# The attention stage's order laid anew on every engine, with a buffer of its own for the second norm's rows

### What is the reference?

```python
x = x + attention(layernorm(x), ctx, ctx, Wq, bq, Wk, bk, Wv, bv, Wo, bo)   # 16 heads, softmax over 120 keys
h = layernorm(x)
out = swiglu(h, shared_gate_up, shared_down)
probs = softmax(h @ gate_weight.T)
top_p, sel = top_k(probs, 2)
top_p = top_p / (sum(top_p) + 1e-8)
for e in range(8):
    out = out + cw[..., e:e + 1] * swiglu(h, experts_gate_up[e], experts_down[e])   # cw: top_p at sel, else 0
x = x + out
```

### What does the change do?

Each engine's `turn` gets another order and other distances between the pairs; the waits of TensorE's functions and the PSUM banks of the first stage's results are set to fit (their new waits are left out of the diff below). The second norm writes a tile of its own, `xn2`, from which the transpose for the router and the store of the shared rows now read; `fill_rows`, which copies it twice into `rows`, moves from GpSimd to ScalarE. The token numbers come from a table of all pairs instead of a row that is advanced in each turn. `norm1_apply` stays on GpSimd, now in the turn of its own pair. The first weight tiles and rows of the second stage are fetched inside the last turns, the zero rows behind each expert's region are halved (`TAIL`) and stored later.

```diff
 SHARED_AT = SPARE_AT + SPARE * TILE
-TAIL = 4
+TAIL = 2
 AHEAD = 3
...
 
-SHAPE_CONSTS = [P, P, P, 2, EXPERTS, EXPERTS, ROUTED_TILES, SHARED_TILES, SHARED_TILES, TAIL * ROW, 4]
+SHAPE_CONSTS = [P, P, P, 2, EXPERTS, EXPERTS, ROUTED_TILES, SHARED_TILES, SHARED_TILES, TAIL * ROW, PAIRS * 2 * TOP]
 SMALL_WEIGHTS = [D, D, D, D, D, D, EXPERTS, 2, 2, 1]
...
         ones = sb("ones", [P, P], BF16)
-        token_i = sb("token_i", [P, 4], I32)
         minus_half = sb("minus_half", [P, 2])
...
         var2, rstd2 = sb("var2", [P, 2]), sb("rstd2", [P, 2])
+        xn2 = sb("xn2", [P, 2, D])
         rows = sb("rows", [P, 2, TOP, ROW])
...
         scores, shifted = bank[0:TILES32], bank[TILES32:]
-        b_xT, b_q, b_k, b_v = bank[2], bank[2], bank[0], bank[6]
-        b_max, b_pv = (bank[5], bank[4]), (bank[5], bank[4])
-        b_heads, b_full, b_wo = bank[2], bank[3], bank[3]
-        b_n2T, b_router, b_rank = bank[5], bank[1], bank[1]
+        b_xT, b_q, b_k, b_v = bank[0], bank[3], bank[2], bank[4]
+        b_max, b_pv = (bank[7], bank[5]), (bank[5], bank[6])
+        b_heads, b_full, b_wo = bank[3], bank[0], bank[1]
+        b_n2T, b_router, b_rank = bank[5], bank[1], bank[2]
         unit_banks = ((bank[2], bank[3]), (bank[4], bank[5]), (bank[4], bank[5]), (bank[0], bank[1]))
...
                 need(sp, "xn2_done", 2 * p + 2)
-                sp.dma_start(routed[bass.ds(p * TILE + SHARED_AT, TILE), 0:D].rearrange("(h p) d -> p h d", p=P), rows[:, :, 0, 0:D])\
+                sp.dma_start(routed[bass.ds(p * TILE + SHARED_AT, TILE), 0:D].rearrange("(h p) d -> p h d", p=P), xn2[:])\
                   .then_inc(s["shared_stored"], 16)
...
             def turn(t_):
+                load_piece(t_ - 3)
+                store_piece(t_ - 4)
                 store_x1(t_ - 5)
                 load_x_again(t_ - 4)
-                store_shared(t_ - 6)
-                load_piece(t_ - 2)
-                load_ctx(t_ - 2)
-                store_piece(t_ - 2)
-                load_x(t_ - 1)
+                load_ctx(t_ - 1)
+                load_x(t_)
+                store_shared(t_ - 5)
 
...
                 turn(n)
-            for n in range(PIECES, PAIRS + DEEP):
-                turn(n)
-
-            sp.wait_ge(s["split_stored"], 16 * PIECES)
-            sp.wait_ge(s["tags_stored"], 16 * 4)
-            sp.wait_ge(s["shared_stored"], 16 * PAIRS)
-            sp.wait_ge(s["heads_ready"], 2)
 
...
 
-            load_rows(0, 0, True)
-            load_units(0, 0, range(UNITS), True)
-            load_rows(1, 1, True)
-            load_units(1, 1, range(UNITS), True)
-            load_rows(2, 2, True)
+            for n in range(PIECES, PAIRS):
+                turn(n)
+            sp.wait_ge(s["split_stored"], 16 * PIECES)
+            sp.wait_ge(s["heads_ready"], 2)
+            for n in range(PAIRS, PAIRS + DEEP):
+                if n < PAIRS + 2:
+                    load_units(n - PAIRS, n - PAIRS, range(UNITS), True)
+                if n == PAIRS + 2:
+                    sp.wait_ge(s["tags_stored"], 16 * 4)
+                    sp.wait_ge(s["shared_stored"], 16 * AHEAD)
+                    for tile in range(AHEAD):
+                        load_rows(tile, tile, True)
+                turn(n)
+            sp.wait_ge(s["shared_stored"], 16 * PAIRS)
+            for j in range(1, SLOTS):
+                tile_loads(-1, j)
             sp.wait_ge(s["tails_ready"], 1)
...
                   .then_inc(s["tails_stored"], 16)
-            for j in range(1, SLOTS):
-                tile_loads(-1, j)
             with sp.Fori(0, SHARED_TURNS) as k:
...
             sp.wait_ge(s["zeros_stored"], 16 * (SPARE + 1))
+            sp.wait_ge(s["tails_stored"], 16 * EXPERTS)
             sp.wait_ge(s["scattered"], 16 * 2 * TOP * PAIRS)
...
             sp.wait_ge(s["x1_stored"], 16 * PAIRS)
-            sp.wait_ge(s["tails_stored"], 16 * EXPERTS)
             sp.wait_ge(s["added"], 32 * TILES_B)
...
                 need(pool, "rows_filled", p)
-                need(pool, "scattered", 64 * p)
                 need_apart(pool, "rstd2_done", p + 1)
-                pool.tensor_scalar(rows[:, h, 0, 0:D], x1[:, h, :], mv2[:, h, 0:1], rstd2[:, h:h + 1], ALU.subtract, ALU.mult)\
+                pool.tensor_scalar(xn2[:, h, :], x1[:, h, :], mv2[:, h, 0:1], rstd2[:, h:h + 1], ALU.subtract, ALU.mult)\
                     .then_inc(s["xn2_done"], 1)
 
-            def fill_rows(p):
-                if not live(p):
-                    return
-                need(pool, "scattered", 64 * p)
-                need_apart(pool, "xn2_done", 2 * p + 2)
-                pool.tensor_copy(rows[:, :, 1, 0:D], rows[:, :, 0, 0:D]).then_inc(s["rows_filled"], 1)
-
             def fill_tokens(p):
...
                     return
-                need(pool, "scattered", 64 * p)
-                need_apart(pool, "tokens_filled", 2 * p)
-                pool.tensor_copy(rows[:, :, :, AT_TOKEN].bitcast(I32), token_of.rearrange("p (h n) -> p h n", n=TOP))
-                pool.tensor_copy(token_i[:], token_of).then_inc(s["tokens_filled"], 1)
-                need_apart(pool, "tokens_filled", 2 * p + 1)
-                pool.tensor_scalar(token_of, token_i[:], float(TILE), None, ALU.add).then_inc(s["tokens_filled"], 1)
+                need_apart(pool, "scattered", 64 * p)
+                pool.tensor_copy(rows[:, :, :, AT_TOKEN].bitcast(I32),
+                                 token_of[:, bass.ds(p * (2 * TOP), 2 * TOP)].rearrange("p (h n) -> p h n", n=TOP))\
+                    .then_inc(s["tokens_filled"], 1)
 
             def scatter(p, j):
...
                     return
-                if isinstance(p, int) and p == PAIRS - 1:
-                    pool.wait_ge(s["tails_stored"], 16 * EXPERTS)
-                need(pool, "rows_ready", p + 1)
-                need(pool, "weights_done", p + 1)
-                need(pool, "rows_filled", p + 1)
-                need_apart(pool, "tokens_filled", 2 * p + 2)
+                if j == 0:
+                    need(pool, "rows_filled", p + 1)
+                    need(pool, "weights_done", p + 1)
+                    need(pool, "tokens_filled", p + 1)
+                    need_apart(pool, "rows_ready", p + 1)
                 pool.indirect_dma_start(routed[:, :], bass.IndirectOffsetOnAxis(rows_i[:, j:j + 1], 0),
...
             def turn(t_):
-                norm1_apply(t_ - 1, 0)
-                norm1_apply(t_ - 1, 1)
-                fill_rows(t_ - 4)
-                split_low(t_ - 1)
-                scatter(t_ - 4, 0)
-                scatter(t_ - 4, 1)
-                scatter(t_ - 4, 2)
-                scatter(t_ - 4, 3)
+                split_low(t_ - 3)
                 var1_of(t_)
-                var2_of(t_ - 3)
                 rstd1_of(t_)
-                rstd2_of(t_ - 3)
-                norm2_apply(t_ - 3, 0)
-                norm2_apply(t_ - 3, 1)
-                fill_tokens(t_ - 3)
+                norm1_apply(t_, 0)
+                var2_of(t_ - 4)
+                rstd2_of(t_ - 4)
+                fill_tokens(t_ - 5)
+                norm2_apply(t_ - 4, 0)
+                norm2_apply(t_ - 4, 1)
+                norm1_apply(t_, 1)
+                scatter(t_ - 5, 0)
+                scatter(t_ - 5, 1)
+                scatter(t_ - 5, 2)
+                scatter(t_ - 5, 3)
 
...
 
+            def fill_rows(p):
+                if not live(p):
+                    return
+                need(act, "scattered", 64 * p)
+                need(act, "xn2_done", 2 * p + 2)
+                act.activation(rows[:, :, :, 0:D], xn2[:].unsqueeze(2).broadcast_to([P, 2, TOP, D]), ACT.Copy)\
+                   .then_inc(s["rows_filled"], 1)
+
             def logits_out(p):
...
             def turn(t_):
-                xT_out(t_ - 1)
-                top_exp(t_ - 4)
-                k_out(t_ - 1, 0, 0)
                 k_out(t_ - 1, 0, 1)
...
                 k_out(t_ - 1, 1, 1)
-                q_out(t_ - 1, 0)
-                q_out(t_ - 1, 1)
                 exps(t_ - 2, 1, 0)
                 exps(t_ - 2, 1, 1)
+                top_exp(t_ - 5)
                 exps(t_ - 2, 1, 2)
-                split_high(t_)
+                fill_rows(t_ - 5)
                 exps(t_ - 2, 1, 3)
                 oT_out(t_ - 2, 0)
+                o_fullT_out(t_ - 3)
+                oT_out(t_ - 2, 1)
                 v_out(t_ - 1)
-                oT_out(t_ - 2, 1)
+                xn2T_out(t_ - 4)
+                split_high(t_ - 2)
                 exps(t_ - 1, 0, 0)
                 exps(t_ - 1, 0, 1)
-                xn2T_out(t_ - 3)
+                xT_out(t_)
                 exps(t_ - 1, 0, 2)
                 exps(t_ - 1, 0, 3)
-                logits_out(t_ - 3)
-                o_fullT_out(t_ - 2)
+                logits_out(t_ - 4)
+                q_out(t_, 0)
+                q_out(t_, 1)
+                k_out(t_, 0, 0)
 
...
             def next_row_of(p):
...
                     return
```

(183 more changed lines are left out.)

50 lines of the change are left out of this document (21 added, 29 removed).

### Where does the old version spend its time?

How to read it: one execution, slowest core, us unless ns; L and a number is a source line. 1 busy time by engine, 2 the same in 40 slices (tenths; PEclk the granted TensorE clock), 3 DMA queues, 4 the chain that set the end, 5 groups by cost and what they waited for, 6 DMA issues and landing times.

```text
span 1664.0 us, 45942 instructions
## 1 busy us (share of the span) xinstructions
PE 1430.8 (86%) x14603; PEld 1332.4 (80%) x14604; DVE 747.6 (45%) x2161; ACT 620.1 (37%) x1355; POOL 675.1 (41%) x752
## 2 busy tenths in 40 slices
PE   6777774777777876499999999999999999999997
PEld 4655553655555665499999999999999999999996
DVE  4555552555555664334434443434444444444442
ACT  4544442444444553122333333333333333333331
POOL 3455553555555454133333233333333333333233
PEclk9988886888887988699999999999999999999999
DMA  3343437223332221688777878877878878787875
GB/s 108 101 122 116 124 114 89 91 91 91 91 91 91 65 60 39 162 220 252 236 247 241 242 231 254 247 235 236 252 233 247 247 237 254 231 258 227 254 224 136
DMA packets 192018, 294.81 MB, mean 177 GB/s; under 512 B 25823, under 2 KB 130010, under 8 KB 191962
## 3 DMA queue, kind: packets, MB, share of 16 engines
q1 hardware_dynamic: 158202, 272.04, 51.2%
q0 software_dynamic: 33760, 22.04, 8.7%
HBM read 242.72 MB, written 51.36 MB: 177 GB/s over the span
## 4 chain that ended last, share of the span: by engine, by line
PE 56%; DMA 4%; issue 3%; SPq 1%; POOL 1%; DVE 1%; ACT 1%; POOLq 0%; DVEq 0%; ACTq 0%
PE bank L1022 55%; DMA out_rows<-weighted,rows_in 1%; DMA w_tile<-split_weights 1%; PE bank L1342 1%; DMA routed_rows<-rows,rows_i 1%; POOL routed_rows L451 1%; ACT probsT L556 0%; POOL rows L422 0%; SPq L354 0%; SPq L331 0%; PE bank L1254 0%; SPq L355 0%; POOLq L95 0%; POOLq L78 0%; DVE max_cols L700 0%
## 5 line engine op out<-in xcount | busy, mean ns | idle before, releaser
L1022 PE MATMUL bank<-x_high,w_tile 128*128 128x256 f32 x3090 | 573.7, 287 | 9.8 <-DMA w_tile<-split_weights 4.4
L500 POOL DMA_INDIRECT out_rows<-weighted,rows_in x206 | 320.7, 1557 | 618.0 <-DMA out_rows<-weighted,rows_in 322.2
L1022 PEld LDWEIGHTS bank<-x_high,w_tile 128*128 128x128 f32 x3090 | 483.0, 193 | 11.9 <-issue 5.9
L1022 PE MATMUL bank<-x_low,w_tile 128*128 128x256 f32 x1545 | 438.6, 284 | 0.0
L1022 PE MATMUL bank<-down_weights,hidden_unit 128*128 x3296 | 385.2, 275 | 1.7 <-DVE hidden_unit L978 1.7
L1022 PEld LDWEIGHTS bank<-down_weights,hidden_unit 128*128 128x128 f32 x3296 | 377.6, 192 | 1.9 <-issue 1.9
L975 DVE TENSOR_TENSOR hidden_unit<-bank,silu_unit 128x512 f32<-128x512 f32 x309 | 213.6, 691 | 269.6 <-ACT silu_unit L648 269.6
L1022 PEld LDWEIGHTS bank<-x_low,w_tile 128*128 128x128 f32 x1545 | 297.7, 193 | 0.0
L648 ACT ACTIVATE silu_unit<-bank 128x512 f32<-128x512 f32 x309 | 184.5, 597 | 282.0 <-PE bank L1022 282.0
L451 POOL DMA_INDIRECT routed_rows<-rows,rows_i x128 | 127.9, 999 | 285.4 <-DVE rows_i L883 219.0
L556 ACT ACTIVATE probsT<-bank 120x512 f32<-120x512 f32 x256 | 137.4, 600 | 95.8 <-PE bank L1022 95.8
(11 more groups left out here) (113 smaller groups left out, 1357.3 us busy)
## 6 DMA issues: line engine op xcount, KB each, us to landing
w_tile<-split_weights SPq DMA_DIRECT2D x309, 512.0 KB, 5.1
w_tile<-split_weights SPq DMA_DIRECT2D x103, 384.0 KB, 4.5
split_weights<-split_piece SPq DMA_DIRECT2D x27, 640.0 KB, 3.3
rows_in<-routed_rows SPq DMA_DIRECT2D x103, 130.0 KB, 2.2
raw_piece<-in_up_pieces SPq DMA_DIRECT2D x27, 320.0 KB
x_in<-in_x SPq DMA_DIRECT2D x32, 128.0 KB, 3.1
x_again<-in_x SPq DMA_DIRECT2D x32, 128.0 KB
out_rows<-x SPq DMA_DIRECT2D x32, 128.0 KB
```

The costliest lines, as they stand in the source:

```text
L500: pool.indirect_dma_start(out[:, :], bass.IndirectOffsetOnAxis(rows_in[slot][:, half, AT_TOKEN:].bitcast(I32), 0), weighted[n][half][:], N ...
L1022: return pe.matmul(o_, l_, r_, start=start, stop=stop)
```

### What were the times without the change?

| what | value |
|---|---|
| time, median of 3 runs | 1668.3 us (1664.37 to 1669.27) |
| the profiled execution's own time | 1666.84 us |
| its span | 1664.0 us |
| busy over the span: TensorE matmul, its weight loads | 1430.8 us (86%), 1332.4 us (80%) |
| busy over the span: VectorE, ScalarE, GpSimd | 747.6 us (45%), 620.1 us (37%), 675.1 us (41%) |
| 300 to 460 us: TensorE busy, granted clock | 115.18 of 160 us, 0.83 |
| 300 to 460 us: VectorE, ScalarE, GpSimd busy | 85.49, 76.38, 90.27 us |
| 660 to 700 us: TensorE busy, granted clock | 12.82 of 40 us, 0.57 |
| 720 to 1000 us: TensorE busy, granted clock | 279.54 of 280 us, 1.00 |

### Did it help?

The kernel now needs 7.5% less time.

The kernel after takes 1538.45 us (median of 4 runs, 1535.10 to 1545.64) against 1666.34 us of the kernel before, measured again beside it (4 runs, 1656.21 to 1669.27): a ratio of 0.9248, 95% interval 0.9196 to 0.9301. The profiled execution has a span of 1537.5 us, 126.5 us less than before.

What follows compares the result with a forecast made beforehand. The prediction took the first stage to be bound by a chain round all engines, the second by busy TensorE. Its terms, 108 - 10 + 12 = 110 us of gain, gave 1558 us, range 1512 to 1625 us.

Steps and rivals of the forecast that it cites:

- This term: First stage, turns with a weight piece: issuing the piece first in SyncE's turn takes most of 3.3 us off each of 27.
- A turn of 17.0 us: First stage: a turn with a piece falls from 21.0 to 17.0 us, 27 x 4.0 = 108 us in all.
- the new interleaving: First stage: the shared banks are interleaved anew, for which the prediction put only 0.7 us a turn.
- the 10 us deducted for filling and for contention with the down weights: First stage: about 10 us of the gain is lost to turns of filling and contention with the down weights.
- The handover term: Passage to the second stage, 27.8 us: gives back about 12 us, norm 2 not awaiting scatters, weights and rows already there.
- The feared way: ScalarE, first stage: fill_rows awaits scatters and holds exponentials back; 32 turns add 42 us, for 1710 us; slower 0.06.

### Why was the prediction right, and where its steps missed?

**The result.** The forecast was 1558 us, within 1512 to 1625 us, with a chance of 0.92 for faster; measured were 1538.45 us against 1666.34 us. The gain is 128 us where 110 us were forecast.

**The main cause is the weight piece that came late, and it acts in two ways.** In the old order ScalarE stood 4.4 to 5.7 us in 21 of the 27 turns with a piece, and 22.1 us in one, for a load that SyncE issued behind the residual's store; the exponential behind it, the attention products and the second score products all waited. Moving that one load to the front of SyncE's turn, in the kernel before and with nothing else changed, took it from 1658.4 to 1590.7 us (ratio 0.9613, 0.9570 to 0.9657), about half of the change's gain. The wait itself was one part: over the ten turns from pair 15, the time from the end of a pair's first maxima to its second score products fell from 5.0 to 1.9 us. The other was TensorE's clock: after 3.97 us of idleness its granted clock was 0.50, which is 1.2 GHz, and 16 score products took 1.98 us instead of 1.09 us; with the load moved, the time from the start of these products to the end of their maxima fell from 4.3 to 3.5 us. The Trainium skill (TensorE: Matmul & The Clock Gate, section "Part 1: The HAM clock gate") says that the clock has just these two levels and follows how busy the engine has been of late; the trace agrees, with 1.00 and 0.50 in the windows around those two groups of products.

**This term was mis-sized.** The prediction put 3.3 us on the piece in each of 27 turns, 89 us: a turn with a piece less a turn without one. Alone it was worth 68 us, and by the two traces the turn went from 20.8 to 17.9 us, 2.9 us. What then held it was another part of the turn, no shorter than before: from the second maxima to the next pair's first score products, 8.1 us, in which heads, projection, residual and the router follow each other through the same four banks.

**The rest of the gain comes from the new order, and the router's part moved out of that stretch is the likely cause, not a shown one.** The new order does rank, sums, weights and row numbers a turn later, between the first and the second maxima of a pair. Averaged over the ten turns from pair 15, that last stretch takes 6.8 us in the change and 8.2 us in the kernel before with its load moved. With these steps put back ahead of the first score products, and the rest of the change kept, the stretch grew from 6.6 to 9.5 us, the turn from 16.5 to 20.2 us, and the kernel took 1668.4 us, ratio to before 1.004 (1.0016 to 1.0063). But that run is not the old order with the piece early: in its last three turns, where no piece plays a role, it takes 19.6 us a turn where the kernel before takes 17.4. It shows that the router's place can cost that much in the new order, and not that moving it gained as much. A part of the excess is seen in the trace: with the router's part put back TensorE again stands 4.3 us in each turn, the granted clock behind that is 0.50, and the same 16 products take 1.98 us. VectorE also waited 1.67 us there for an exponential of the top logits that came late on ScalarE. What the router's part is worth alone, and what the other moved functions and the new banks are worth, stays open. Nor was it tried what the own buffer is worth by itself: in the new order the second norm of a pair stands ahead of the scatter of the pair before, which with one buffer would never come free.

**A turn of 17.0 us was forecast, 16.2 us came.** The prediction put only 0.7 us a turn on the new interleaving. Against the kernel before with its load moved, the change took another 1.7 us off the average turn (17.9 to 16.2 us), and 0.4 us of that is one turn alone, the one in which SyncE also issues tags and zero rows: 36.4 us there, 27.5 us in the change. So the piece was put too high and the rest of the order too low, and that the errors partly cancel in the sum is luck. Of the 10 us deducted for filling and for contention with the down weights little is seen: the stretch up to pair 1 grew by 0.7 us, and the turns in which the down weights are loaded take 16.2 us on average, as long as the others.

**The handover term had the wrong mechanism.** For the passage from the last pairs to the second stage 12 us were forecast, because the second norm would no longer wait for scatters and because weights and rows would be there already. From the last pair's values to the first expert product it was 53.5 us before and 47.4 us after, 6.1 us. From the transpose of a late pair's second norm, from which the prediction counted, it was 27.8 us before and 21.0 us after. The early fetch has no part in that which could be measured: with it undone the ratio to before was 0.926, against 0.9248. The first expert product waits for x_low, the low part of its input rows, which stands behind eleven table steps on VectorE, and did so before (4.1 us) and after (4.9 us). The second norm had waited for GpSimd to issue four scatters ahead of it, 1.3 us apart, and for their landing only 0.6 us at 663 us. Nor is it free of the scatters after the change: it waits for the copy into `rows`, and that waits for their landing. The last six pairs brought 14.9 us more (17.2 to 14.7 us each), which the sum had not counted.

**The feared way hardly occurred.** The prediction's strongest doubt was that the copy into `rows`, once on ScalarE, waits for the scatters and holds the exponentials back. It takes 0.67 us a turn, and in 26 of its 32 times it waits 0.1 us or less. In the other six it waits 15.4 us in all, 4.0 us in the turn with the tags and the rest from 498 us on. In the last turns, where no exponentials are left, the second norm stands behind it on GpSimd, and TensorE stands idle for that norm:

```profile
539.23 0.63 ACT L576 ACTIVATE rows<-xn 128x512 f32<-128x512 f32 x1 [5.91 <-DMA routed_rows<-rows,rows_i]
...
540.12 1.58 POOL L423 TENSOR_SCALAR xn<-x,mv,rstd 128x128 f32<-128x128 f32 x2 [0.59 <-ACT rows L576]
...
541.85 0.66 PE L1248 MATMUL bank<-shape_consts,xn 128*128 128x128 f32 x2 [7.01 <-POOL xn L423]
```

### What carries over to other kernels?

In a stage where engines hand each other small pieces, no engine full, cut the turn at the resource that comes round (here the four banks of the scores) and time each part: a busy share says nothing, and the part that a fix leaves untouched is the next limit. A load issued behind a store in an in-order queue inherits the store's wait, and moving one line gave about half of what the whole new schedule gave here. Look at the granted clock behind an idle gap of TensorE, for a gap may cost its own length and then slower products. To price one part of a change, add it to the old kernel and undo it in the new one; then look at turns in which the other parts play no role, for they tell whether the undoing brought the old order back or made a third one.

### What did the runs show of the hardware?

**A small instruction held for a long one of another engine.** In the kernel after, VectorE's cast of 128x4 elements takes 1.68 us at 353.29 us where it takes 0.17 us before; it ends at 354.97 us, as GpSimd's low split of 128x640 elements, which runs from 353.39 us, ends at 354.94 us. In 23 of its 32 times the cast runs beside a low split, with a median of 1.68 us, and in the other nine it takes 0.17 us. In the kernel before with the piece's load moved, a VectorE comparison of two SBUF operands is held in the same way, for 1.13 us:

```profile
334.31 1.54 POOL L458 TENSOR_TENSOR split_piece<-raw_piece,split_piece 128x640 fp32r<-128x640 f32 x1
...
334.75 1.13 DVE L778 TENSOR_TENSOR less_top<-top_logits 128x16 f32<-128x16 f32 x1
```

It ends at 335.88 us, the split at 335.85 us. In 21 of 32 times the comparison runs beside the split (median 1.12 us), in the other eleven it takes 0.18 us. The maxima, which read PSUM, are not held: one of them takes 0.65 us beside a split (72 times in the kernel before) and 0.65 us without one. Moving the cast and its neighbours out of the split's way brought the median cast to 0.30 us and the kernel to 1516.3 us (ratio to before 0.9155, 0.9116 to 0.9193). The Trainium skill (SBUF — State Buffer, section "SBUF: two separate sides") says that VectorE and GpSimd share one pair of SBUF ports under an exclusive lock, which the one that starts first holds for its whole instruction, and that VectorE needs it in its two-port modes or, against a GpSimd instruction that reads SBUF, with two SBUF inputs. The ends of these instructions agree with it; the recorded starts agree for the comparison, which starts 0.44 us behind the split, and not for the cast, which starts 0.10 us ahead of it and is held all the same.

**TensorE's clock was at its lower level behind the long idle stretches, and sometimes behind shorter ones.** Three turns show it: 3.97 us idle and 1.98 us for the next score products before, 2.37 us idle and 1.09 us after, 4.34 us idle and 1.98 us with the router's part put back. But in four turns of the kernel after, 2.66 or 2.67 us idle are followed by some 1.7 us, and in a fifth, with 2.65 us idle, by 1.09 us:

```profile
372.85 1.72 PE L1020 MATMUL bank<-k_ab,q_ab 32*128 32x240 f32 x16 [2.66 <-DVE x L735]
```

The granted clock is 0.61 from 372.8 to 374.5 us, a mean of both levels. So the length of one gap alone doesn't say what comes behind it. The mean granted clock from 300 to 460 us was 0.83, 0.93 and 0.83.
